# Moving the row normalisation of each MoE unit from ScalarE to GpSimd in a one-core attention and mixture-of-experts kernel

## The chip, the core and the metric

The kernel runs on one core of a Trainium2 chip. The metric is the device time of one execution in microseconds (us); lower is better. A core has TensorE (PE in the rows; its weight loads are PEld), VectorE (DVE), ScalarE (ACT), GpSimd (POOL) and SyncE (SP, which issues most DMAs here). Each engine works through its own instructions in the order in which they are written, and they wait for one another only through semaphores. So an instruction that waits holds back everything written behind it on its engine.

## The reference

Input is `x` of 32 sequences x 256 tokens x 128 features, float32. With `ln` the layer norm without scale and shift, the reference computes

```python
x = x + ln(attention(ln(x), wqkv, wo))       # causal linear attention, 16 heads of 8
x = x + ln(ffn(ln(x)))                       # four MoE layers, one after another

# one MoE layer: 4 experts, top 2 per token
probs = softmax(x @ rw + rb);  vals, idx = top_k(probs, 2);  vals = vals / vals.sum(-1)
xhat  = (x - mean(x)) * rsqrt(var(x) + 1e-5)
h_e   = gelu((xhat * g_e + b_e) @ w1_e + b1_e)       # 128 -> 512
y_e   = h_e @ w2_e + b2_e                            # 512 -> 128
x     = x + sum over the two chosen experts of vals_e * y_e
```

The change is about `xhat` of the four MoE layers.

## The kernel before, in words

The first part (up to about 405 us of the profiled span) is the attention. It also routes the tokens for the first MoE layer and scatters their rows to a table in HBM (`regions`), sorted by the pair of experts that they chose. On GpSimd this routing is `a_choose`, `a_place` and `a_rows_out` (four indirect DMAs of 128 rows).

The second part is the four MoE layers. The tokens of a layer are cut into units of 512 rows (four blocks of 128 rows). A layer has 21 units: 16 main units, whose rows all chose the same two experts, and 5 joining units of one expert each, for the rows that are left over. Half of TensorE's work for an expert is a chunk, 128 of the 512 hidden features. A main unit is 8 chunks and a joining unit is 4. In a layer the order is 11 main units, 5 joining units, 5 main units. The rows of those last main units get the results of the joining units added by VectorE ("joined sums", L1514), which it does between the other work of the units around the change of layer. There are 84 units and 592 chunks in all.

One unit goes through the engines so:

- SyncE loads the 512 rows from `regions` into one of ten buffers `row` (line `rows_in`).
- VectorE computes mean and variance of the rows: `stats(n)`, L1483 and L1488, into `pmv`.
- GpSimd computes the reciprocal deviation `prs` and the negated mean times it `pnmr`: `rstd(n)`, four instructions on 128x4 values, L1268 to L1273, the third one a power.
- ScalarE computes `xh = row * prs + pnmr`: `normed(n)`, L1382, four instructions of 128x128, one for each block of rows.
- TensorE transposes `xh` into PSUM (`x_transposes(n)`, L1822), ScalarE writes the high part `xTh` (L1389), VectorE the remainder `xTl` (L1493).
- For each chunk TensorE does three matmuls with w1 (L1835 to L1837), ScalarE the gelu `hg` (L1398). For each two chunks ScalarE writes the high part `hh` (L1404) and VectorE the remainder `hl = hg - hh` (L1477, both inputs in SBUF). TensorE does three matmuls with w2 per chunk (L1849 to L1851), ScalarE takes the sum out as `yb` (L1410).
- TensorE turns `yb` to tokens and adds the router's columns (`y_tokens`, L1868, in the last layer L1866). VectorE adds them into `row` and `nrow` (L1540, L1544), chooses the experts of the next layer (L1552 to L1573), ScalarE does one tanh (L1367), and VectorE finds the places of the rows (L1580 to L1585; the update of `base`, L1583, frees the PSUM bank that `y_tokens` wants next).
- GpSimd copies the row numbers (`identify`, L1294), writes the gates (L1303, L1304) and the places (L1308) and scatters the new rows with four indirect DMAs (`rows_out`, L1312).
- In the last layer VectorE and GpSimd compute a final layer norm's values (`last_rstd`, L1279 to L1284), ScalarE applies it (`last_normed`, L1417), and GpSimd adds the rows to the output with four indirect DMAs (`add_to_output`, L1321).

The order of the work is written out by hand. Each engine has one loop over `j`, in which a step stands for two chunks of TensorE, and the number beside a call says how far it runs ahead of or behind TensorE. `n = BEGINS.get(2 * (j + 10))` calls `rstd(n)` ten steps before unit `n` begins; ScalarE calls `normed(n)` with `j + 7`; TensorE does `x_transposes(n)` 14 chunks, seven steps, before the unit begins. Within a step GpSimd's order is: `rstd`, `identify`, `gates` and `rows_out`, `add_to_output`, `last_rstd`. A main unit is four steps and a joining unit two.

Of the kernel before, what the change touches and what calls it, by code (L numbers as in the profile page):

```python
# [8 lines left out]
ALU = mybir.AluOpType  # L9
# [67 lines left out]
def sandwich_kernel(nc, x, wqkv, wo, router_w, router_b, ln_g, ln_b, w1, b1, w2, b2, out):  # L77
    ctx = ExitStack()
    with ctx:
# [90 lines left out]
        def wait(eng, signal, count):  # L170
            if count > 0:
                eng.wait_ge(signal, count)
# [856 lines left out]
        with exp:  # L1029
# [57 lines left out]
            def blk(b):  # L1087
                return slice(b * P, (b + 1) * P)
# [172 lines left out]
            def _(pool):  # L1261
                g = nc.gpsimd

                def rstd(n):
                    pool.wait_ge(p_mv, n + 1)
                    wait(pool, p_xh, n - 1)
                    q = n % 2
                    g.tensor_tensor(ve[q][:], mv[q][:, :, 1], epsc[:], ALU.add).then_inc(p_ve, 1)  # L1268
                    g.tensor_scalar(ngm[q][:], mv[q][:, :, 0], -1.0, None, ALU.mult)
                    pool.wait_ge(p_ve, n + 1)  # L1270
                    g.tensor_tensor(rs[q][:], ve[q][:], half[:], ALU.pow).then_inc(p_rs, 1)
                    pool.wait_ge(p_rs, n + 1)
                    g.tensor_tensor(nmr[q][:], ngm[q][:], rs[q][:], ALU.mult).then_inc(p_nm, 1)  # L1273

                def last_rstd(m):
# [7 lines left out]
                    pool.wait_ge(f_rs, n + 1)  # L1283
                    g.tensor_tensor(fnmr[:], fngm[:], frs[:], ALU.mult).then_inc(f_nm, 1)  # L1284

                def prior_rows_out(r):
                    wait(pool, s_scat[r % 2], r // 2 * NB * 16)

# [42 lines left out]
                g.memset(joined_of[:], 0.0).then_inc(s_ir, 1)  # L1331
                pool.wait_ge(s_ir, 1)
                a_choose(pool, NT - 2)
                for n in range(3):
                    rstd(n)
                a_rows_out(pool, NT - 3, range(NB))
                a_place(pool, NT - 2)
                a_choose(pool, NT - 1)
                rstd(3)
                a_rows_out(pool, NT - 2, range(NB))  # L1340
                a_place(pool, NT - 1)
                a_rows_out(pool, NT - 1, range(NB))
                for j in range(TOTAL // 2 + 14):
                    n = BEGINS.get(2 * (j + 10))
                    if n is not None and n > 3:
                        rstd(n)
                    m = ENDS.get(2 * (j - 4))
                    if main(m):
                        identify(m)
                    m = ENDS.get(2 * (j - 8))  # L1350
                    if routed(m):
                        gates(tile_of(m) + NT)
                        rows_out(tile_of(m) + NT, layer(m) + 1)
                    if last_layer(m):
                        add_to_output(m)
                    m = ENDS.get(2 * (j - 7))
                    if last_layer(m):
                        last_rstd(m)

            @block.scalar  # L1360
            def _(act):
# [11 lines left out]

                def split_w2(w):
                    a.activation(wst2[:, 0:F], wr2[:], ACT.Identity).then_inc(s_whigh, 1)

                def normed(n):
                    act.wait_ge(p_nm, n + 1)
                    wait(act, p_xT_ps, n - 1)
                    q = n % 2  # L1380
                    for b in range(NB):
                        last = a.activation(xh[q][:, blk(b)], row[n % ROWBUFS][:, b, 0:D], ACT.Identity, scale=rs[q][:, b:b + 1], bias=nmr[q][:, b:b + 1])  # L1382
                    last.then_inc(p_xh, 1)

                def x_high(n):
                    act.wait_ge(p_xT_ps, n + 1)
# [45 lines left out]
                a.activation(arow[(NT - 1) % AROWS][:, :, D:LW], ps_q[:, 0:NB * L * E].rearrange("p (b e) -> p b e", b=NB),  # L1432
                             ACT.Identity).then_inc(z_lu, 1)
                first_counts(NT - 2)
                normed(0)
                x_high(0)
                normed(1)
                gelu(0)
                gelu(1)
                for j in range(TOTAL // 2 + 10):  # L1440
                    if j < TOTAL // 2:
                        high(j)
                        for c in range(2):
                            if 2 * j + 2 + c < TOTAL:
                                gelu(2 * j + 2 + c)
                    n = BEGINS.get(2 * (j + 4))
                    if n is not None and n:
                        x_high(n)
                    if j >= 4 and j % 2 == 0 and (j - 4) // 2 < H:
                        y_out((j - 4) // 2)  # L1450
                    m = ENDS.get(2 * (j - 8))
                    if routed(m):
                        tanh(tile_of(m) + NT)
                    if last_layer(m):
                        last_normed(m)
                    n = BEGINS.get(2 * (j + 7))
                    if n is not None and n > 1:
                        normed(n)
                    if j == 6:
                        first_counts(NT - 1)  # L1460
                    for half_way in range(2):
                        n = BEGINS.get(2 * (j - 2 * half_way))
                        if n is not None and layer(n) + 1 < L and n % NU in SPLIT_AT:
                            w = (layer(n) + 1) * E + n % NU // 4 - 1
                            if half_way:
                                split_w2(w)
                            else:
                                split_w1(w)
# [452 lines left out]
```

## Time and profile before

| | us |
|---|---|
| median of three runs | 1578.39 (1576.26 to 1583.17) |
| the profiled execution | 1576.51 |
| its span | 1574.6 |

| engine | busy us (share of the span) | instructions |
|---|---|---|
| PE | 1389.8 (88%) | 11037 |
| DVE | 1233.7 (78%) | 3763 |
| ACT | 1117.9 (71%) | 1979 |
| POOL | 850.5 (54%) | 1535 |

The profile is of one execution. TensorE's matmuls are pipelined and the ends of their rows are modelled: rows of 0.39 us follow one another every 0.23 us, so gaps in front of a row say more than its busy sum. A row of the timeline is start, duration, engine, line, operation, tiles; "x4" merges four in a row; the bracket behind it is the time for which the engine stood idle before, and what ended that. The mean clock that was granted to TensorE is 0.95 of full speed.

### The profile page before, as it was taken

Reading aid. Unit: us, or ns where it says so; the run is one execution under the profiler, and the core shown is the slowest. Engines: PE = TensorE matmul, PEld = TensorE weight load, DVE = VectorE, ACT = ScalarE, POOL = GpSimd, SP = SyncE. Lnnn points to the kernel's source line nnn. Section 1 sums busy time; section 2 is a strip of 40 time slices with the busy share of each in tenths; the row PEclk is TensorE's granted clock in tenths of the full one; section 3 lists DMA queues with packets and bytes.
Section 4 is the critical chain, followed back from the end, with each engine's and each line's share of the span. In section 5 each row is a group of like instructions: output and inputs, shape, how many; then the busy total and the mean of one; then the engine's idle time right before and its main releaser. Section 6 shows DMA issues by size and latency. Waiting matters only on the chain.

```text
span 1574.6 us, 36962 instructions
## 1 busy us (share of the span) xinstructions
PE 1389.8 (88%) x11037; PEld 1086.1 (69%) x11037; DVE 1233.7 (78%) x3763; ACT 1117.9 (71%) x1979; POOL 850.5 (54%) x1535
## 2 busy tenths in 40 slices
PE   6999999998679998999899999989989998888991
PEld 4666566566557877777787777778877776776770
DVE  6988788887358888788888878888887888677782
ACT  4444344442467898878788888778988788899881
POOL 2246556677665565345355534445563346787456
PEclk9998898998689999999999999999999999999995
DMA  7964565641657877665787766668766757886642
GB/s 280 400 264 137 220 245 201 232 169 31 167 163 223 250 228 212 194 180 169 211 251 227 221 184 200 180 192 262 228 214 181 213 170 199 214 206 159 178 105 21
DMA packets 181109, 314.11 MB, mean 199 GB/s; under 512 B 37568, under 2 KB 117808, under 8 KB 180528
## 3 DMA queue, kind: packets, MB, share of 16 engines
q1 hardware_dynamic: 159408, 288.27, 58.3%
q0 software_dynamic: 21504, 23.48, 6.4%
q8 instruction: 91, 1.49, 0.4%
q14 instruction: 106, 0.87, 0.2%
HBM read 205.20 MB, written 113.72 MB: 203 GB/s over the span
## 4 chain that ended last, share of the span: by engine, by line
PE 36%; issue 13%; DVE 12%; ACT 9%; POOL 4%; POOLq 0%; ACTq 0%; DVEq 0%
PE ps_h L1835 5%; PE ps_h L1837 5%; PE ps_h L1836 5%; PE ps_q L1868 5%; PE ps_y L1849 4%; PE ps_y L1851 4%; PE ps_y L1850 4%; ACT xh L1382 3%; ACT hh L1404 3%; DVE row L1540 2%; PE ps_t L1822 1%; DVE pbn L1483 1%; DVE hl L1477 1%; DVE row L1514 1%; POOL out_dram L1321 1%
## 5 line engine op out<-in xcount | busy, mean ns | idle before, releaser
L1398 ACT ACTIVATE hg<-ps_h,bb 128x512 f32<-128x512 f32 x592 | 387.7, 686 | 158.1 <-PE ps_h L1837 156.5
L1477 DVE TENSOR_TENSOR hl<-hg,hh 128x1024 fp32r<-128x1024 f32 x296 | 360.6, 1219 | 164.4 <-ACT hh L1404 164.3
L1404 ACT ACTIVATE hh<-hg 128x1024 fp32r<-128x1024 f32 x296 | 313.4, 1059 | 2.4
L1312 POOL DMA_INDIRECT regions<-nrow,posi x192 | 226.6, 1180 | 85.3 <-issue 47.9
L1835 PE MATMUL ps_h<-xTh,w1b 128*128 128x512 f32 x592 | 255.7, 432 | 8.4 <-ACT hg L1398 6.8
L1837 PE MATMUL ps_h<-xTh,w1b 128*128 128x512 f32 x592 | 234.9, 397 | 0.0
L1849 PE MATMUL ps_y<-hh,w2b 128*128 128x512 f32 x592 | 234.3, 396 | 0.0
L1836 PE MATMUL ps_h<-xTl,w1b 128*128 128x512 f32 x592 | 234.3, 396 | 0.0
L1851 PE MATMUL ps_y<-hh,w2b 128*128 128x512 f32 x592 | 233.3, 394 | 0.0
L1850 PE MATMUL ps_y<-hl,w2b 128*128 128x512 f32 x592 | 232.2, 392 | 0.0
L1868 PE MATMUL ps_q<-ir,yb 128*128 128x140 f32 (+2 forms) x888 | 138.8, 288 | 66.4 <-DVE base L1583 42.2
L1868 PEld LDWEIGHTS ps_q<-ir,yb 128*128 128x128 f32 x888 | 120.0, 192 | 94.7 <-issue 59.1
L1268 POOL TENSOR_TENSOR pve<-pmv,epsc 128x4 f32<-128x4 f32 x84 | 35.5, 423 | 213.7 <-DVE pmv L1488 213.6
L1382 ACT ACTIVATE xh<-row,pnmr,prs 128x128 f32<-128x128 f32 x336 | 138.0, 489 | 11.0 <-POOL pnmr L1273 11.0
L1837 PEld LDWEIGHTS ps_h<-xTh,w1b 128*128 128x128 f32 x592 | 113.0, 191 | 25.5
L1835 PEld LDWEIGHTS ps_h<-xTh,w1b 128*128 128x128 f32 x592 | 113.2, 191 | 24.9 <-ACT hg L1398 8.1
L1850 PEld LDWEIGHTS ps_y<-hl,w2b 128*128 128x128 f32 x592 | 112.5, 190 | 25.3
L1851 PEld LDWEIGHTS ps_y<-hh,w2b 128*128 128x128 f32 x592 | 112.2, 190 | 25.3
L1849 PEld LDWEIGHTS ps_y<-hh,w2b 128*128 128x128 f32 x592 | 112.4, 190 | 24.7
L1321 POOL DMA_INDIRECT out_dram<-fin,fidi x64 | 103.4, 1615 | 43.6 <-ACT fin L1417 23.9
L1836 PEld LDWEIGHTS ps_h<-xTl,w1b 128*128 128x128 f32 x592 | 113.7, 192 | 15.0
L1410 ACT ACTIVATE yb<-ps_y,bb 128x512 f32<-128x512 f32 x148 | 102.0, 689 | 2.8 <-PE ps_y L1851 2.7
(280 smaller groups left out, 2630.2 us busy)
## 6 DMA issues: line engine op xcount, KB each, us to landing
w1b<-w_split SPq DMA_DIRECT2D x148, 512.0 KB, 4.1
w2b<-w_split SPq DMA_DIRECT2D x148, 512.0 KB, 4.6
regions<-zero SPq DMA_DIRECT2D x14, 4326.0 KB, 24.6
row<-regions SPq DMA_DIRECT2D x84, 294.0 KB, 4.4
w_split<-wst SPq DMA_DIRECT2D x32, 512.0 KB, 5.1
wr<-in_L_ffn_w_dram SPq DMA_DIRECT2D x32, 256.0 KB, 4.8
regions<-regions SPq DMA_DIRECT2D x24, 294.0 KB, 4.3
x<-in_L_attn_x_dram SPq DMA_DIRECT2D x16, 256.0 KB, 3.1
```

The lines of the kernel that those rows point to most:

```text
L1312: g.indirect_dma_start(out=regions[layer % 2], out_offset=bass.IndirectOffsetOnAxis(ap=posi[r % 2][:, b:b + 1], axis=0), in_=nrow[r % 2][: ...
L1382: last = a.activation(xh[q][:, blk(b)], row[n % ROWBUFS][:, b, 0:D], ACT.Identity, scale=rs[q][:, b:b + 1], bias=nmr[q][:, b:b + 1])
L1398: a.activation(hg[c // 2 % PAIRS][:, c % 2 * TILE:(c % 2 + 1) * TILE], ps_h[c % BANKS][:], ACT.Gelu, bias=bb[h % BBUFS][:, c % FC:c % FC + ...
L1404: a.activation(hh[j % PAIRS][:], hg[j % PAIRS][:], ACT.Identity).then_inc(hi, 1)
L1477: v.tensor_tensor(hl[n][:], hg[n][:], hh[n][:].bitcast(F32), ALU.subtract).then_inc(lo, 1)
L1835: mm(o[:], w[:, high], xTh[n % 2][:], start=True, stop=False)
L1836: mm(o[:], w[:, high], xTl[n % 2][:], start=False, stop=False)
L1837: mm(o[:], w[:, low], xTh[n % 2][:], start=False, stop=True).then_inc(s1, 1)
L1849: mm(y[:], w[:, high], hh[j][:, cols_], start=k == 0, stop=False)
L1850: mm(y[:], w[:, high], hl[j][:, cols_], start=False, stop=False)
L1851: last = mm(y[:], w[:, low], hh[j][:, cols_], start=False, stop=k == FC - 1)
L1868: last = mm(o, y, ir[:, 0:width(n)], start=True, stop=True)
```

## The change

`normed(n)` becomes a function of GpSimd. It computes the same with four `tensor_scalar` (multiply by `prs`, add `pnmr`) in place of four activations, and waits for the same two things: `pnmr` of this unit, and that TensorE has transposed unit `n - 2`, whose buffer it writes. GpSimd's loop calls it at `j + 8`, right behind the place of `rstd`; ScalarE's loop no longer has it. For the first four units the calls stand between the routing steps of the last token tiles.

```diff
@@ GpSimd
+                def normed(n):
+
+                    pool.wait_ge(p_nm, n + 1)
+                    wait(pool, p_xT_ps, n - 1)
+                    q = n % 2
+                    for b in range(NB):
+                        last = g.tensor_scalar(xh[q][:, blk(b)], row[n % ROWBUFS][:, b, 0:D], rs[q][:, b:b + 1], nmr[q][:, b:b + 1], ALU.mult, ALU.add)
+                    last.then_inc(p_xh, 1)
...
                 a_choose(pool, NT - 2)
-                for n in range(3):
+                for n in range(2):
                     rstd(n)
+                    normed(n)
+                rstd(2)
                 a_rows_out(pool, NT - 3, range(NB))
+                normed(2)
                 a_place(pool, NT - 2)
                 a_choose(pool, NT - 1)
                 rstd(3)
+                normed(3)
                 a_rows_out(pool, NT - 2, range(NB))
...
                     n = BEGINS.get(2 * (j + 10))
                     if n is not None and n > 3:
                         rstd(n)
+                    n = BEGINS.get(2 * (j + 8))
+                    if n is not None and n > 3:
+                        normed(n)
@@ ScalarE
-                def normed(n):
-                    act.wait_ge(p_nm, n + 1)
-                    wait(act, p_xT_ps, n - 1)
-                    q = n % 2
-                    for b in range(NB):
-                        last = a.activation(xh[q][:, blk(b)], row[n % ROWBUFS][:, b, 0:D], ACT.Identity, scale=rs[q][:, b:b + 1], bias=nmr[q][:, b:b + 1])
-                    last.then_inc(p_xh, 1)
...
                 first_counts(NT - 2)
-                normed(0)
                 x_high(0)
-                normed(1)
...
-                    n = BEGINS.get(2 * (j + 7))
-                    if n is not None and n > 1:
-                        normed(n)
```

On ScalarE, in the middle of the MoE part, before the change:

```order
L1404 ACTIVATE hh<-hg 128x1024
L1398 ACTIVATE hg<-ps_h,bb 128x512 x2
L1382 ACTIVATE xh<-row,pnmr,prs 128x128 x4
L1404 ACTIVATE hh<-hg 128x1024
L1398 ACTIVATE hg<-ps_h,bb 128x512 x2
```

The four `xh` stand between two gelus and the `hh` that VectorE's remainder waits for; after the change nothing stands there.

On GpSimd, where a layer's joining units are prepared, before the change (two `rstd`, the scatter of an earlier unit's rows, the next `rstd`):

```order
L1273 TENSOR_TENSOR pnmr<-pngm,prs 128x4
L1294 COPY nrow<-row 128x4
L1303 TENSOR_SCALAR nrow<-th 128x4
L1304 TENSOR_SCALAR nrow<-th 128x4
L1308 TENSOR_SCALAR posi<-posf 128x4
L1312 DMA regions<-nrow,posi 52736x147 x4
L1268 TENSOR_TENSOR pve<-pmv,epsc 128x4
L1269 TENSOR_SCALAR pngm<-pmv 128x4
L1271 TENSOR_TENSOR prs<-pve,half 128x4
L1273 TENSOR_TENSOR pnmr<-pngm,prs 128x4
```

And after the change (line numbers are those of the changed kernel, where L1303 is `identify` and L1321 the scatter):

```order
L1273 TENSOR_TENSOR pnmr<-pngm,prs 128x4
L1292 TENSOR_SCALAR xh<-row,prs,pnmr 128x128 x4
L1303 COPY nrow<-row 128x4
L1312 TENSOR_SCALAR nrow<-th 128x4
L1313 TENSOR_SCALAR nrow<-th 128x4
L1317 TENSOR_SCALAR posi<-posf 128x4
L1321 DMA regions<-nrow,posi 52736x147 x4
L1268 TENSOR_TENSOR pve<-pmv,epsc 128x4
L1269 TENSOR_SCALAR pngm<-pmv 128x4
L1271 TENSOR_TENSOR prs<-pve,half 128x4
L1273 TENSOR_TENSOR pnmr<-pngm,prs 128x4
L1292 TENSOR_SCALAR xh<-row,prs,pnmr 128x128 x4
```

Four new instructions stand ahead of the scatter of each main unit. Where units are joining ones, `rstd` of the next unit comes between a unit's own `rstd` and its `xh`, and a whole scatter can too. In a stretch of main units `xh` comes right behind the `rstd` of its own unit.

## Rows read from the trace of the kernel before

**Rows 1.** The page, parts 1 and 5 (busy us; mean ns of one; idle before).
```profile
PE 1389.8 (88%) x11037; PEld 1086.1 (69%) x11037; DVE 1233.7 (78%) x3763; ACT 1117.9 (71%) x1979; POOL 850.5 (54%) x1535
L1382 ACT ACTIVATE xh<-row,pnmr,prs 128x128 f32<-128x128 f32 x336 | 138.0, 489 | 11.0 <-POOL pnmr L1273 11.0
```
**Rows 2.** Windows: stretch, its length, busy us of PE, PEld, DVE, ACT, POOL, clock, DMA.
```profile
450.00:1250.00 800.00, 732.73 (x3814) 604.46 (x3815) 659.90 (x2085) 658.41 (x1102) 389.07 (x606) 0.98 0.70 209
1335.00:1450.00 115.00, 100.28 (x477) 80.58 (x476) 82.13 (x257) 108.00 (x190) 87.85 (x110) 0.99 0.80 199
```
**Rows 3.** Timeline of PE, 983.5 to 1029 us: the transposes, one waiting row.
```profile
999.59 0.60 PE L1822 MATMUL ps_t<-ident,xh 128*128 128x128 f32 x4
1005.58 0.93 PE L1868 MATMUL ps_q<-ir,yb 128*128 128x136 f32 x6 [1.74 <-DVE base L1583]
1015.07 0.60 PE L1822 MATMUL ps_t<-ident,xh 128*128 128x128 f32 x4
1028.62 0.60 PE L1822 MATMUL ps_t<-ident,xh 128*128 128x128 f32 x4
```
**Rows 4.** Chain of waits, 961 to 977 us: start, length, what.
```profile
961.82 1.25 ACT xh L1382 x3
963.07 0.96 ACT hh L1404
```
**Rows 5.** Chain of waits, 440 to 1575 us: shares by line.
```profile
by line: issue 17.2%; PE ps_h L1835 7.2%; PE ps_h L1837 7.1%; PE ps_h L1836 7.0%; PE ps_q L1868 6.6%; PE ps_y L1849 6.2%; PE ps_y L1851 6.2%; PE ps_y L1850 6.1%; ACT xh L1382 3.9%; ACT hh L1404 3.7%; DVE row L1540 2.2%; PE ps_t L1822 2.0%; 
```
**Rows 6.** Who waited for whom, 961 to 977 us: total, times, longest.
```profile
DVE hl L1477 <- ACT hh L1404: 1.6, 1, 1.6
```
**Rows 7.** POOL's groups by line and form: busy us, mean ns.
```profile
L1271 POOL TENSOR_TENSOR prs<-pve,half 128x4 f32<-128x4 f32 x84 | 88.4, 1053 | 0.0
L1304 POOL TENSOR_SCALAR nrow<-th 128x4 f32<-128x4 f32 x48 | 9.0, 188 | 0.0
L495 POOL COPY ir<-ident 128x128 f32<-128x128 f32 x1 | 0.3, 285 | 0.0
```
**Rows 8.** Timeline of POOL, 404 to 410 us, one routing step.
```profile
407.64 0.38 POOL L258 TENSOR_SCALAR a_cc<-a_mm 128x64 f32<-128x64 f32 x1
```
**Rows 9.** Timeline of DVE, 846.8 to 849 us.
```profile
847.37 1.19 DVE L1477 TENSOR_TENSOR hl<-hg,hh 128x1024 fp32r<-128x1024 f32 x1
```
**Rows 10.** Timeline of POOL, 840 to 864 us.
```profile
847.53 1.09 POOL L1268 TENSOR_TENSOR pve<-pmv,epsc 128x4 f32<-128x4 f32 x1 [7.03 <-DVE pmv L1488]
849.90 0.20 POOL L1273 TENSOR_TENSOR pnmr<-pngm,prs 128x4 f32<-128x4 f32 x1
...
858.98 0.22 POOL L1268 TENSOR_TENSOR pve<-pmv,epsc 128x4 f32<-128x4 f32 x1
...
860.50 0.20 POOL L1273 TENSOR_TENSOR pnmr<-pngm,prs 128x4 f32<-128x4 f32 x1
```
**Rows 11.** Timeline of DVE: the same operation at two times of the attention.
```profile
221.90 0.69 DVE L583 TENSOR_TENSOR qcumk<-qT,cumk 128x512 f32<-128x512 f32 x1
340.12 0.78 DVE L583 TENSOR_TENSOR qcumk<-qT,cumk 128x512 f32<-128x512 f32 x1
```
**Rows 12.** Timeline of POOL, 340 to 341 us.
```profile
340.04 0.31 POOL L285 TENSOR_TENSOR a_tq<-counted,base 128x64 f32<-128x64 f32 x1
```
**Rows 13.** Timeline of PE, 862 to 896 us: transposes of units 12 and 16 (layer 1).
```profile
863.07 0.60 PE L1822 MATMUL ps_t<-ident,xh 128*128 128x128 f32 x4
...
894.20 0.60 PE L1822 MATMUL ps_t<-ident,xh 128*128 128x128 f32 x4
```
**Rows 14.** Timeline of POOL, 1387 to 1407 us, in the last layer.
```profile
1388.21 0.20 POOL L1284 TENSOR_TENSOR fnmr<-fngm,frs 128x4 f32<-128x4 f32 x1
...
1390.89 1.66 POOL L1321 DMA_INDIRECT out_dram<-fin,fidi  x1 [2.35 <-ACT fin L1417]
```
**Rows 15.** Timeline of ACT, 1388 to 1403 us.
```profile
1388.44 1.65 ACT L1417 ACTIVATE fin<-nrow,fnmr,frs 128x128 f32<-128x128 f32 x4 [0.44 <-POOL fnmr L1284]
...
1402.80 1.65 ACT L1417 ACTIVATE fin<-nrow,fnmr,frs 128x128 f32<-128x128 f32 x4 [0.48 <-POOL fnmr L1284]
```
**Rows 16.** Timeline of ACT, 459 to 462 us, and of PE, 465 us.
```profile
459.73 1.65 ACT L1382 ACTIVATE xh<-row,pnmr,prs 128x128 f32<-128x128 f32 x4 [6.45 <-POOL pnmr L1273]
465.00 1.06 PE L1822 MATMUL ps_t<-ident,xh 128*128 128x128 f32 x4
```

## The prediction

> **What bounds the kernel now.** I read the page's busy shares first. TensorE is the busiest engine (88%), then VectorE and ScalarE, and GpSimd has the most room (54%) [rows 1]. A share over the whole span hides that stages differ, so the busy time by stretch comes next. In the 800 us of the first three MoE layers PE is busy for 732.7 us, DVE for 659.9, ACT for 658.4 and POOL for 389.1. In the last layer, 1335 to 1450 us, it is ACT that is nearly full (108.0 of 115) and POOL goes up to 87.9 [rows 2].
>
> Then the timeline of PE, one unit at a time, marked by the transposes. Two kinds of main unit show. From 1015.07 to 1028.62 a unit takes 13.55 us and PE waits for nothing: it is bound by TensorE, and no relief elsewhere can shorten it. From 999.59 to 1015.07 a unit takes 15.48 us, and inside it PE stands idle for 1.74 us in front of `y_tokens`, waiting for VectorE's `base` [rows 3]. This is the kind in which VectorE also adds joined sums. I count 15 of it in the four layers (the last and the first four of a layer around each of three changes of layer, twelve with an idle time of 1.69 to 1.76 us, and one unit behind the joining ones in each of three layers with 1.8).
>
> The chain of waits says what the late `base` hangs on: ACT does the four `xh`, then `hh` [rows 4], and DVE had been idle for 1.6 us until that `hh` came [rows 6]. From there the chain runs through VectorE's list (statistics, choice of experts, joined sums, places) to `base`, to PE, to the next gelu and back to `xh`: a circle of one unit's length in which the 1.65 us of `xh` is a link. Over the whole second part `xh` has 3.9% of the chain's 1135 us, 44 us [rows 5]. That is the most that this change can take out of the chain. It isn't all in one place: some 28 units have `xh` on the chain.
>
> **What is removed from ScalarE.** 336 activations of 489 ns, 138.0 us busy (they overlap, four take 1.65 us) [rows 1, 16]. Its worth is read stage by stage:
>
> - The units that are bound by PE, or by the tables at a change of layer, more than half of the 84: nothing.
> - The 15 joined-sum units: `hh` comes up to 1.6 us sooner, DVE's idle time of 1.6 us goes [rows 6], and PE's floor of 13.6 us is 1.9 us below the 15.48 [rows 3]. DVE then has hardly any idle time left and is what is late next. Gain up to 1.6 us each; 24 us.
> - Other units with `xh` on the chain (around the joining units, the rest of the 44 us): 1.5 us per layer for three layers, 4.5 us, since most of their waits are for VectorE's tables.
> - The start of the second part: ACT stood for 6.45 us in front of `xh` of unit 4, because the `pnmr` was behind GpSimd's last scatters, with gelus of earlier units queued behind that wait [rows 16]. The wait moves to GpSimd and the gelus go on. But GpSimd has two or three `normed` more in front of unit 4, and the transposes at 465.00 come some 2 to 4 us later. I take this as even, within 5 us either way.
>
> **What is added to GpSimd.** 336 `tensor_scalar` of 128x128 with two scalars from SBUF. The trace has none of this form. Its bounds: below, a copy of 128x128 at 285 ns; above, the power at 1053 ns on 128x4, which is mostly arithmetic [rows 7]. Nearest are the `tensor_scalar` of 128x64 at 380 ns [rows 8] and that of 128x4 at 188 ns [rows 7]. The 128x64 one is a comparison, and with the slope between the two (3.2 ns an element) 128x128 would be 0.58 us; by the copy's, 0.29. I take 0.38, the 128x64 row as it stands, so 1.5 us for a unit.
>
> To this comes waiting. In the rows of 847 us POOL's first `rstd` operation takes 1.09 us, and ends just behind the `hl` that DVE started before it at 847.37 [rows 9, 10]; such a 128x4 operation alone takes 0.2 us, like the `pnmr` of the same rows. So a GpSimd operation that starts while VectorE reads two SBUF inputs is held until that one is done. `hl` runs for a third of the time, so a `normed` of four meets it most times: I add 0.7 us, together 2.2 us a unit.
>
> In stretches of main units this is hidden: `pnmr` is ready 14 to 16 us before the transposes (of unit 12 at 13 us: 850.10 to 863.07 [rows 10, 13]), and POOL is busy for about half of the time [rows 2].
>
> Not hidden is the stretch of the joining units. There a unit is only four chunks, `normed(n)` stands behind `rstd(n + 1)`, and scatters of 8.9 us (850.1 to 858.98 [rows 10]) come between. Following the new order for unit 12: `pnmr` at 850.10, `normed(11)` to 852.3, the scatter to 861.2, `rstd(13)` of 1.7 us (858.98 to 860.70 [rows 10]) to 862.9, `normed(12)` to 865.1. PE wants it at 863.07 [rows 13]: 2 us late. Per pair of joining units POOL has 8.9 + 2 x 1.7 + 2 x 2.2 = 16.7 us to do, and PE goes through a pair in (894.20 - 863.07) / 2 = 15.6 us [rows 13]. It stays behind by about 2 us and no more, as the last scatter of the stretch is followed by main units. Price: 2 us in each of the first three layers, 6 us.
>
> In the last layer GpSimd and ScalarE already wait for each other: `fin` waits 0.44 us for `fnmr`, POOL waits 2.35 us for `fin`, and the distance of two `fin`, 14.36 us, is GpSimd's round [rows 14, 15]. So the relief of ACT (94% busy [rows 2]) brings nothing here: POOL is the bound next to it. `normed` falls into the 2.35 us that POOL waits for `fin`, and its 2.2 us fit just about; what stands behind is the output scatter, and through the next `fnmr` ScalarE itself. At the joining units of this layer the room isn't there. Price: 4 us.
>
> The port works both ways. `normed` begins some 2 us behind VectorE's `pmv`, when DVE is in the choice of experts, `hl` and the joined sums, of the very units whose `base` is late. What the trace has of the effect on DVE is small: `qcumk` took 0.78 us with a GpSimd operation of 128x64 started 0.08 us before it, and 0.69 without [rows 11, 12]. Four operations, each twice as long, at 0.1 us: 0.4 us in each of 15 units, 6 us.
>
> The Trainium skill has a harder rule here, on the page SBUF — State Buffer, in the part on the two sides of the memory: VectorE and GpSimd share a port pair under an exclusive lock, and of a VectorE instruction with two SBUF inputs and a GpSimd instruction that reads SBUF, the one that starts second is fully blocked. For GpSimd held by VectorE this trace agrees (1.09 us). For VectorE held by GpSimd it shows only the 0.09 us. What it would do here is the second rival.
>
> **The sum.** 24 + 4.5 gained, 6 + 4 + 6 lost: 12.5 us net, from the profiled execution's 1576.5 to 1564. That execution is 1.9 us below the median shown, 1578.4; with it, 1566. I state 1564, between the two the lower, since the start may give a little. For the likeliest case alone the range is 1552 to 1571.
>
> **The rivals.**
>
> 1. GpSimd becomes the bound around the joining units and in the last layer. This ends slower. Place: the stretch worked out above. Price: with the slope's 0.58 us, and 0.8 us of waiting, a `normed` is 3.1 us. A pair then takes POOL 18.5 us against 15.6; unit 12 is late by 2 + 2 x 0.9 = 3.8 us, and unit 16, six `normed` and two and a half pairs on, by some 2 + 6 x 0.9 = 7.4. Four layers: 30 us. In the last layer some seven main units exceed the 2.35 us by 0.8 us: 6 us. The start adds 4. With the gain of 28.5 less 6 for the port that is 17.5 slower, 1594. It decides from about 0.48 us an operation, where loss and gain meet. For it speaks that scalars from SBUF have to be fetched; against it the copy of 285 ns.
> 2. The port takes back the gain. In the joined-sum unit each of the four operations, at the 0.38 us, holds a VectorE operation of two SBUF inputs for most of its length: 4 x 0.35 = 1.4 us of the 1.6, in 15 units 21 us rather than 6. Then the sum is 28.5 - 31 = 2.5 us slower, 1579: no change. Against it stands the 0.09 us. By the lock of the Trainium skill's page this is what would come.
> 3. The operations are cheap, near 0.29 us, and the joining stretch keeps its room: 28.5 - 6 + 2 for the start, 24 us faster, 1552 or a little lower.
>
> **How the numbers follow.** Forecast 0.45, rival 1 0.20, rival 2 0.20, rival 3 0.15. A measurement of this kernel can tell about 0.5%, 8 us, from no change. Rival 3 and nine tenths of the forecast are beyond it on the faster side (0.55); rival 2 and the rest of the forecast within (0.24), a part of rival 1 being small too but its rest slower: 0.21. The range goes from 1543 (rival 3 with the start's 5 us and some more of the 44 us) to 1590, most of the way to rival 1.
>
> **What the profile will show.** If I am right: a joined-sum unit between two transposes takes 14.1 to 14.5 us where it took 15.48, and the DVE wait for `hh` in it is gone or below 0.5 us; main units without joined sums stay at 13.6. GpSimd's `xh` group has a mean of 350 to 550 ns with waiting. ACT is near 62% of the span and POOL near 64%. PE waits on `xh` in front of L1822 at units 12 to 16, one to three us a layer. In the last layer the distance of two `fin` stays at 14.4. Wrong in the main step: joined-sum units that stay at 15.4 with VectorE's small operations spread out (rival 2). Wrong in the size: waits of PE for `xh` of more than 5 us a layer (rival 1), or none (rival 3).

## The result

The changed kernel takes 1570.5 us (median of 19 runs, 1561.2 to 1575.5). The kernel before took 1578.4 beside it (19 runs, 1569.2 to 1587.4). The ratio is 0.9955, with a 95% interval of 0.9937 to 0.9974: faster by 0.45%, 7 us, where 14 were forecast. The profiled execution took 1569.3 us, with a span of 1567.2, and the profiles below are of it. The same two rows of the page as in [rows 1]:

```profile
PE 1402.8 (90%) x11037; PEld 1099.1 (70%) x11037; DVE 1247.6 (80%) x3763; ACT 1012.2 (65%) x1643; POOL 1072.3 (68%) x1871
L1292 POOL TENSOR_SCALAR xh<-row,prs,pnmr 128x128 f32<-128x128 f32 x336 | 223.6, 696 | 5.4
```

ScalarE lost 106 us of busy time and GpSimd took on 222. Only 7 us of this show in the time. By stretch, as in [rows 2]:

```profile
450.00:1250.00 800.00, 749.37 (x3869) 619.17 (x3868) 681.47 (x2118) 591.38 (x876) 571.15 (x869) 0.98 0.71 212
1335.00:1450.00 115.00, 96.20 (x440) 77.00 (x440) 77.01 (x233) 89.12 (x141) 100.59 (x142) 0.93 0.70 176
```

In the first three layers PE is busy for 749.4 of 800 us where it was for 732.7: more work in the same time. In the last layer it is the other way. PE has 96.2 busy us where it had 100.3, its clock is 0.93 and not 0.99, and GpSimd is busy for 100.6 of 115 us.

For a ledger I took the time between the transposes of successive units, in each kernel. Units have the numbers 0 to 83, 21 a layer. The first column is the kernel before in us; the others are the difference to it.

| units | before | changed | joins | none | both | own place | constants |
|---|---|---|---|---|---|---|---|
| 0 to 5, start | 72.3 | -5.1 | -4.7 | -9.6 | +1.9 | -4.7 | -7.3 |
| 5 to 11, 24 to 32, 45 to 53, main | 326.1 | -5.7 | -5.7 | -8.5 | +1.3 | -5.0 | -5.6 |
| 18 to 24, 39 to 45, 60 to 66, joined sums | 264.0 | -14.7 | -14.7 | -16.1 | +1.4 | -14.7 | -13.6 |
| 11 to 18, joining units, layer 0 | 73.9 | +3.9 | -0.9 | -4.1 | +1.0 | +2.9 | -0.2 |
| 32 to 39, the same, layer 1 | 71.6 | +3.4 | -0.4 | -2.3 | +5.7 | +2.2 | -1.2 |
| 53 to 60, the same, layer 2 | 72.0 | +3.1 | +0.4 | -1.1 | +3.2 | +3.5 | +0.5 |
| 66 to 74, last layer, main | 118.7 | -2.0 | -1.8 | -0.6 | +0.3 | +11.8 | -2.4 |
| 74 to 81, last layer, joining | 70.1 | +10.0 | +0.2 | -2.2 | +10.9 | +6.7 | +1.5 |

("Changed" sums to -7.1. The other columns are the experiments below: joining units on ScalarE, nobody normalises, both engines do, GpSimd's own place, constants.)

So the change earned 27 us and gave back 20, in the stretches of joining units, half of it in the last layer alone. Each column is one execution, though. The run on the start, below, has the changed kernel's code from unit 6 on, and its four joining stretches came out at +1.7, +2.6, +0.6 and +10.0. The 10 us of the last layer came again; the 10.4 of the first three layers were 4.9 there. Each is read from its rows.

**The gain in joined-sum units**, TensorE's timeline from 975 to 1017 us, beside [rows 3]:

```profile
975.01 0.60 PE L1825 MATMUL ps_t<-ident,xh 128*128 128x128 f32 x4
979.73 0.93 PE L1871 MATMUL ps_q<-ir,yb 128*128 128x136 f32 x6 [0.45 <-DVE base L1586]
989.21 0.60 PE L1825 MATMUL ps_t<-ident,xh 128*128 128x128 f32 x4
993.96 0.93 PE L1871 MATMUL ps_q<-ir,yb 128*128 128x136 f32 x6 [0.47 <-DVE base L1586]
1003.45 0.60 PE L1825 MATMUL ps_t<-ident,xh 128*128 128x128 f32 x4
...
1016.92 0.60 PE L1825 MATMUL ps_t<-ident,xh 128*128 128x128 f32 x4
```

The unit took 15.48 us and takes 14.20 and 14.24. The one behind it is the kind that TensorE bounds: 13.47 us where it was 13.55. PE's wait for `base` went from 1.74 to 0.45. The waits of the same stretch, beside [rows 6]:

```profile
DVE hl L1480 <- ACT hh L1412: 0.3, 1, 0.3
```

VectorE had waited 1.6 us for `hh`. Now it waits 0.3.

**The loss at the joining units.** First GpSimd, from layer 1's first joining units on:

```profile
847.89 0.97 POOL L1321 DMA_INDIRECT regions<-nrow,posi  x1 [0.30 <-issue]
848.88 0.22 POOL L1268 TENSOR_TENSOR pve<-pmv,epsc 128x4 f32<-128x4 f32 x1
...
850.58 2.84 POOL L1292 TENSOR_SCALAR xh<-row,prs,pnmr 128x128 f32<-128x128 f32 x4
853.57 0.20 POOL L1268 TENSOR_TENSOR pve<-pmv,epsc 128x4 f32<-128x4 f32 x1
...
855.21 2.79 POOL L1292 TENSOR_SCALAR xh<-row,prs,pnmr 128x128 f32<-128x128 f32 x4
...
859.61 1.12 POOL L1321 DMA_INDIRECT regions<-nrow,posi  x1 [0.81 <-POOL posi L1317]
```

GpSimd hardly pauses: a scatter ends, then come `rstd` and `xh` of one unit, `rstd` and `xh` of the next, and then the next scatter. Where it had waited 7.03 us for `pmv` at 847.53 [rows 10], it now comes late. What that delays is seen in VectorE's timeline:

```profile
854.37 0.36 DVE L1543 SCALAR_TENSOR_TENSOR row<-ps_q,row 128x136 f32<-128x136 f32 x1 [2.59 <-DMA regions<-nrow,posi]
...
1131.78 0.36 DVE L1543 SCALAR_TENSOR_TENSOR row<-ps_q,row 128x132 f32<-128x132 f32 x1 [3.84 <-DMA regions<-nrow,posi]
```

and then in TensorE's:

```profile
853.47 0.66 PE L1825 MATMUL ps_t<-ident,xh 128*128 128x128 f32 x4 [0.43 <-POOL xh L1292]
...
855.37 0.70 PE L1871 MATMUL ps_q<-ir,yb 128*128 128x136 f32 x4 [1.24 <-issue]
```

The `row` update waits on `s_scat`: there are two `nrow` tables, and before VectorE may overwrite one, the scatter from it must have landed. The scatters are issued behind `xh`, so they land later, and VectorE is held for 2.6 and 3.8 us. By the code TensorE may write `ps_q` again only behind this update; it stands for 1.24 us and goes on when VectorE's `nrow` of 854.65 is done. PE's direct wait for `xh` is the small one (0.43 here, 0.31 and 0.60 in the other two layers). Over 450 to 1335 us the waits of VectorE on this scatter, before and after:

```profile
DVE row L1540 <- DMA regions<-nrow,posi: 5.2, 3, 2.0
```
```profile
DVE row L1543 <- DMA regions<-nrow,posi: 13.4, 5, 3.8
```

**The clock in these stretches.** The wait is only a part of it. The windows of layer 1's stretch, units 32 to 39, before and changed (the clock is the third column from the right):

```profile
855.50:927.11 71.61, 63.87 (x342) 52.43 (x341) 58.63 (x188) 61.50 (x106) 42.34 (x61) 1.00 0.71 224
845.33:920.36 75.03, 68.70 (x341) 56.05 (x340) 58.73 (x186) 52.55 (x79) 58.41 (x94) 0.93 0.69 212
```

TensorE has the same matmuls and is busy for 4.8 us longer. In the four joining stretches the mean granted clock was 0.98, 1.00, 1.00 and 1.00 before and is 0.93, 0.93, 0.98 and 0.87 now. Of the 10.4 us of the first three layers, 5.9 lie in the unit in which VectorE is held, unit 12 of each layer, from its transposes to the next ones (2.0, 1.7 and 2.2 us longer, clock 0.83, 0.82 and 0.84 where it was 1.00). The other 4.5 lie in unit 17 of each layer, the second behind the joining ones. Here it is in layer 0, in the changed kernel and in the run on the start:

```profile
625.96:643.54 17.58, 15.41 (x70) 12.37 (x69) 13.16 (x39) 11.95 (x18) 11.65 (x16) 0.90 0.58 166
631.92:647.66 15.74, 13.81 (x70) 11.15 (x69) 12.74 (x38) 11.96 (x18) 9.79 (x13) 1.00 0.68 193
```

In every run of this document this unit takes 15.5 to 16.4 us at a clock of 1.00 and 17.1 to 18.1 at 0.90 or 0.91. One of the slow ones is in the kernel in which nobody normalises (17.14 us in layer 2). So this part comes and goes between executions, and it isn't GpSimd's lateness alone. Nor does VectorE's wait on the scatter give the loss by itself: in the run on the start it sums to 15.1 us, with 4.9 us lost in the three stretches.

**The last layer.** GpSimd, ScalarE, VectorE and TensorE, each from its timeline from 1398 to 1419 us:

```profile
1398.96 1.55 POOL L1330 DMA_INDIRECT out_dram<-fin,fidi  x1 [0.30 <-issue]
...
1402.23 1.73 POOL L1292 TENSOR_SCALAR xh<-row,prs,pnmr 128x128 f32<-128x128 f32 x4
...
1405.41 0.20 POOL L1284 TENSOR_TENSOR fnmr<-fngm,frs 128x4 f32<-128x4 f32 x1
```
```profile
1405.65 1.65 ACT L1425 ACTIVATE fin<-nrow,fnmr,frs 128x128 f32<-128x128 f32 x4 [6.24 <-POOL fnmr L1284]
```
```profile
1408.27 1.33 DVE L1480 TENSOR_TENSOR hl<-hg,hh 128x1024 fp32r<-128x1024 f32 x1 [7.52 <-ACT hh L1412]
```
```profile
1404.02 0.65 PE L1825 MATMUL ps_t<-ident,xh 128*128 128x128 f32 x4 [1.25 <-POOL xh L1292]
1410.48 0.66 PE L1869 MATMUL ps_q<-ident,yb 128*128 128x128 f32 x2 [5.80 <-issue]
```

GpSimd issues the four output scatters and then does `rstd`, `xh` and `last_rstd`, in this order. The value `fnmr` comes at 1405.6. ScalarE stood for 6.24 us in front of `fin`, with `hh` and the gelus queued behind it. VectorE, whose next operation is `hl`, stood for 7.52 us in front of that `hh`, with the update that frees `ps_q` behind it. PE then had 5.80 us with nothing to do. And this costs a second time:

```profile
1404.70:1410.40 5.70, 0.00 (x0) 0.00 (x0) 2.10 (x4) 4.72 (x9) 5.36 (x12) 0.59 0.00 0
1410.50:1416.20 5.70, 5.70 (x15) 4.55 (x16) 3.69 (x13) 3.93 (x6) 4.79 (x4) 0.52 0.63 133
1416.20:1422.00 5.80, 5.80 (x31) 4.84 (x30) 4.57 (x14) 3.86 (x6) 5.72 (x11) 1.00 0.68 167
```

These are windows again. In the idle time the granted clock is 0.59, and in the 5.7 us after it 0.52, the lower of TensorE's two levels (1.2 GHz), with 15 matmuls. In the next 5.8 us it is 1.00 again, with 31. By the chain a matmul of this stretch takes 0.43 us and then 0.23: thirteen of them at 0.2 us more are 2.6 of the 10 us lost here. Over the whole stretch, units 74 to 81, the clock is 0.87 where it was 1.00, so this gap isn't the only one that is paid twice.

### The profile page after: what moved, and what is told of

It reads as the page before. It is cut to its first block, busy times and chain, and to the rows that moved or that the text cites. A ratio compares the mean times of both kernels' runs of the same rounds, so it can differ in the third digit from the quotient of the medians.

```text
span 1567.2 us, 36962 instructions
## 1 busy us (share of the span) xinstructions
PE 1402.8 (90%) x11037; PEld 1099.1 (70%) x11037; DVE 1247.6 (80%) x3763; ACT 1012.2 (65%) x1643; POOL 1072.3 (68%) x1871
## 4 chain that ended last, share of the span: by engine, by line
PE 38%; DVE 13%; issue 12%; POOL 7%; ACT 4%; DMA 0%; POOLq 0%; DVEq 0%; ACTq 0%
PE ps_h L1838 5%; PE ps_h L1840 5%; PE ps_h L1839 5%; PE ps_y L1852 5%; PE ps_y L1854 5%; PE ps_y L1853 5%; PE ps_q L1871 5%; POOL out_dram L1330 2%; PE ps_t L1825 2%; DVE row L1543 2%; DVE hl L1480 2%; DVE pbn L1486 1%; ACT hh L1412 1%; DVE row L1517 1%; POOL xh L1292 1%
## 5 line engine op out<-in xcount | busy, mean ns | idle before, releaser
L1406 ACT ACTIVATE hg<-ps_h,bb 128x512 f32<-128x512 f32 x592 | 394.3, 683 | 247.6 <-PE ps_h L1840 246.3
L1480 DVE TENSOR_TENSOR hl<-hg,hh 128x1024 fp32r<-128x1024 f32 x296 | 364.4, 1231 | 109.1 <-ACT hh L1412 108.3
L1321 POOL DMA_INDIRECT regions<-nrow,posi x192 | 230.1, 1198 | 84.6 <-issue 45.7
L1838 PE MATMUL ps_h<-xTh,w1b 128*128 128x512 f32 x592 | 258.8, 437 | 1.5 <-DVE xTl L1496 1.4
L1840 PE MATMUL ps_h<-xTh,w1b 128*128 128x512 f32 x592 | 237.7, 402 | 0.0
L1292 POOL TENSOR_SCALAR xh<-row,prs,pnmr 128x128 f32<-128x128 f32 x336 | 223.6, 696 | 5.4
L1871 PEld LDWEIGHTS ps_q<-ir,yb 128*128 128x128 f32 x888 | 122.0, 193 | 72.3 <-issue 46.7
L1840 PEld LDWEIGHTS ps_h<-xTh,w1b 128*128 128x128 f32 x592 | 114.5, 193 | 26.4
L1330 POOL DMA_INDIRECT out_dram<-fin,fidi x64 | 106.0, 1657 | 36.6 <-issue 20.4
L1838 PEld LDWEIGHTS ps_h<-xTh,w1b 128*128 128x128 f32 x592 | 115.5, 195 | 17.6 <-DVE xTl L1496 1.8
```

What stands on the lines that cost most here:

```text
L1292: last = g.tensor_scalar(xh[q][:, blk(b)], row[n % ROWBUFS][:, b, 0:D], rs[q][:, b:b + 1], nmr[q][:, b:b + 1], ALU.mult, ALU.add)
L1321: g.indirect_dma_start(out=regions[layer % 2], out_offset=bass.IndirectOffsetOnAxis(ap=posi[r % 2][:, b:b + 1], axis=0), in_=nrow[r % 2][: ...
L1406: a.activation(hg[c // 2 % PAIRS][:, c % 2 * TILE:(c % 2 + 1) * TILE], ps_h[c % BANKS][:], ACT.Gelu, bias=bb[h % BBUFS][:, c % FC:c % FC + ...
L1480: v.tensor_tensor(hl[n][:], hg[n][:], hh[n][:].bitcast(F32), ALU.subtract).then_inc(lo, 1)
L1838: mm(o[:], w[:, high], xTh[n % 2][:], start=True, stop=False)
L1840: mm(o[:], w[:, low], xTh[n % 2][:], start=False, stop=True).then_inc(s1, 1)
```

## The experiments

My theory after the result: the gain in joined-sum units is real, what GpSimd does at the memory port hardly hurts VectorE, and the losses come from GpSimd being late in the stretches of joining units. The rivals were: the port costs VectorE a part of the gain, or the losses are TensorE's wait for `xh` alone. All times are ratios to the kernel before, run on the same chip beside each (17 runs with a median of 1576.9 for the first four, 21 with 1574.7 for the rest).

**Joining units back on ScalarE.** Units 11 to 17 of each layer are normalised by ScalarE, in its old place, all others by GpSimd.

```diff
+ON_ACT = {n for n in range(N) if 11 <= n % NU <= 17}
@@ GpSimd, normed(n)
+                    if n in ON_ACT:
+                        return
@@ ScalarE, called at BEGINS.get(2 * (j + 7)) as before
+                def normed(n):
+                    if n not in ON_ACT:
+                        return
...
+                        last = a.activation(xh[q][:, blk(b)], row[n % ROWBUFS][:, b, 0:D], ACT.Identity, scale=rs[q][:, b:b + 1], bias=nmr[q][:, b:b + 1])
```

> As the changed kernel, but in every layer the units 11 to 17 (the five joining ones and the two behind them) are normalised by ScalarE again, at its old place; all other units stay with GpSimd. Theory A (the loss lies in GpSimd's order around the joining units: the transposes of unit 12 wait for xh, the scatters and the final layer norm's values come late): from the transposes of unit 11 to those of unit 18 the changed kernel took 3.9, 3.4 and 3.1 us longer than before in the first three layers and 10.0 us in the last; all of it comes back, so 18 to 20 us below the changed kernel's 1570, near 1551. Rival (the loss there is contention for SBUF, which any GpSimd normalisation in the layer brings): less than half comes back, 1562 or more.

Measured: 1550.7 us (6 runs, 1542.1 to 1552.4), ratio 0.9822 (0.9787 to 0.9857), as expected. The column "joins" of the ledger keeps the 14.7 us of the joined-sum units, and the losses of +3.9, +3.4, +3.1 and +10.0 have become -0.9, -0.4, +0.4 and +0.2. The waits of ScalarE for `fnmr` from 1300 to 1480 us, in the changed kernel and in this one:

```profile
ACT fin L1425 <- POOL fnmr L1284: 10.9, 4, 6.2
```
```profile
ACT fin L1443 <- POOL fnmr L1291: 1.9, 3, 0.8
```

VectorE's wait for the scatter, 13.4 us in the changed kernel, is 1.7 here, and the clock of the four stretches is back at 0.98, 1.00, 0.98 and 0.98.

**Nobody normalises.** TensorE transposes the raw rows, so the result is another one; VectorE's joined sums wait for the transposes in place of `xh`.

```diff
@@ GpSimd: normed(n) and its calls are gone
@@ TensorE, x_transposes(n)
-                    pe.wait_ge(p_xh, n + 1)
+                    pe.wait_ge(p_nm, n + 1)
-                        last = nc.tensor.transpose(ps_t[:, blk(b)], xh[n % 2][:, blk(b)], ident[:])
+                        last = nc.tensor.transpose(ps_t[:, blk(b)], row[n % ROWBUFS][:, b, 0:D], ident[:])
```

> Removal alone: nobody normalises the rows; TensorE transposes the raw rows as soon as pnmr is there (the normalisation is left out of what is computed). It shows what ScalarE's relief is worth without any price on GpSimd. Theory A: a joined-sum unit takes 13.9 to 14.2 us (before 15.48, changed 14.24), as VectorE took no more than 0.1 us of harm from the port; the joining units lose nothing; in the last layer GpSimd's round of 14.4 us per main unit stays or comes down to PE's 13.8. Time near 1545. Rival (the port takes a good part of the gain in the changed kernel): joined-sum units at 13.6, 0.6 us below the changed kernel's, and the time below 1538.

Measured: 1528.5 us (6 runs, 1523.5 to 1540.7), ratio 0.9702 (0.9661 to 0.9742), 17 us below the expectation. What it was meant for is in its rows, TensorE's timeline between two joined-sum units:

```profile
950.74 0.60 PE L1809 MATMUL ps_t<-ident,row 128*128 128x128 f32 x4
...
964.86 0.60 PE L1809 MATMUL ps_t<-ident,row 128*128 128x128 f32 x4
```

The unit takes 14.12 us with no `xh` on any engine, and 14.24 with it on GpSimd. So the port costs such a unit 0.1 us, and 14.1 us are left of it without any `xh`. What the kernel gained beyond the expectation lies mostly in the start (-9.6) and the joining stretches (-7.5 and -2.2), where `xh` on ScalarE too had been on the path.

**Both.** ScalarE normalises as before, and GpSimd computes the same once more into a spare tile that nobody reads.

```diff
@@ GpSimd, normed(n)
-                        last = g.tensor_scalar(xh[q][:, blk(b)], ...
+                        last = g.tensor_scalar(xtwo[:, blk(b)], ...
@@ VectorE, joined_sum: waits for it before it overwrites row
+                        dve.wait_ge(p_two, n + 1)
```

> Addition alone: ScalarE normalises as before, and GpSimd computes the same four operations too, at the places of the changed kernel, into a spare tile that nobody reads. Theory A (the price is GpSimd's own order: scatters and final values come late around the joining units and in the last layer; nobody waits for xh here): main units without joined sums stay at 13.6, joined-sum units at 15.5 to 15.7, the first three layers' joining stretches lose 1 to 2 us each, the last layer 8 to 15, the start 3 to 6: near 1598. Rival (the port): joined-sum units rise to 16 or more and hl gets longer by over 0.1 us on average; over 1605.

Measured: 1603.2 us (6 runs, 1599.6 to 1605.0), ratio 1.0158 (1.0125 to 1.0192). TensorE waits for ScalarE's `xh` here, and the profile shows nobody waiting for GpSimd's. The joining stretches still lose 1.0, 5.7, 3.2 and 10.9 us (1 to 2 were expected in each of the first three, 8 to 15 in the last; the start lost 1.9 for 3 to 6). So the losses are not the wait for `xh`. They come with what stands behind it on GpSimd, the scatters and `fnmr`; VectorE's wait on the scatter is 10.3 us from 450 to 1335 us:

```profile
DVE row L1559 <- DMA regions<-nrow,posi: 10.3, 4, 3.4
```
```profile
ACT fin L1435 <- POOL fnmr L1286: 10.7, 8, 4.0
```

(the second from 1300 to 1480 us). A joined-sum unit takes 15.60 us, 0.12 more than in the kernel before: the port's price again.

**The start.** As the first experiment, with `ON_ACT = {n for n in range(N) if n < 6}`: only the first six units back on ScalarE.

> As the changed kernel, but the first six units are normalised by ScalarE at its old places. Theory: the changed kernel gained 7 us up to the transposes of unit 11, 5 of them behind unit 4, because ScalarE no longer stood for 6.45 us in front of xh of unit 4 with gelus behind it. Then this kernel loses 5 to 7 us against the changed one: 1576. Rival (the gain at the start comes from ScalarE's lower load in units 6 to 10 and from earlier row loads, not from the wait): within 2 us of the changed kernel's time.

Measured: 1578.3 us (12 runs, 1560.5 to 1583.6), ratio 1.0002 (0.9969 to 1.0034). The wait of [rows 16] is back:

```profile
460.81 1.65 ACT L1408 ACTIVATE xh<-row,pnmr,prs 128x128 f32<-128x128 f32 x4 [6.46 <-POOL pnmr L1280]
```

and the stretch from unit 4 to 5, 4.9 us shorter in the changed kernel, is 0.05 shorter here. So the start is worth about 5 us, most of what the change brings in sum. The profiled execution itself took 1570.2 us, no more than the changed kernel: its first three joining stretches were 5.5 us shorter, as said below the ledger. The 5 us rest on the stretch and on the medians of the two kernels, not on that one time.

**The own place.** GpSimd normalises a unit right behind its own `rstd`, at `j + 10`, and not behind the `rstd` of the unit after it at `j + 8`.

```diff
@@ GpSimd's loop, behind rstd(n)
-                    n = BEGINS.get(2 * (j + 8))
-                    if n is not None and n > 3:
                         normed(n)
```

> As the changed kernel, but GpSimd's loop calls normed(n) at once behind rstd(n), not two steps later; so around the joining units no rstd of the next unit and no scatter comes between. The work is the same. Theory B (what costs there is the amount of GpSimd's work ahead of the scatters and of fnmr: VectorE waits for scattered rows, ScalarE for fnmr): nothing much comes back, the stretch from unit 11 to unit 18 stays 2.5 us or more above before in each of the first three layers and 8 us or more in the last; time 1566 to 1574. Theory C (the step of the prediction: xh of unit 12 is late because it stands behind the next rstd and a scatter): most of the 3.1 to 3.9 us a layer comes back, and time is 1561 or less.

Measured: 1580.2 us (12 runs, 1572.6 to 1585.3), ratio 1.0027 (0.9996 to 1.0057), slower than the 1566 to 1574 expected. The losses of the joining stretches stay (15.3 us for 20.4); GpSimd has just as much to do before a scatter. And in the main units of the last layer it is 13.8 us worse than the changed kernel (+11.8 for -2.0). There `xh` now stands in front of an earlier `last_rstd`:

```profile
ACT fin L1423 <- POOL fnmr L1284: 20.0, 10, 4.9
```

**Constants for the two scalars.** GpSimd does `row * 1.0 + 0.0` at the same place, so no scalars are read from SBUF and the rows go on without normalisation.

```diff
-                        last = g.tensor_scalar(xh[q][:, blk(b)], row[n % ROWBUFS][:, b, 0:D], rs[q][:, b:b + 1], nmr[q][:, b:b + 1], ALU.mult, ALU.add)
+                        last = g.tensor_scalar(xh[q][:, blk(b)], row[n % ROWBUFS][:, b, 0:D], 1.0, 0.0, ALU.mult, ALU.add)
```

> As the changed kernel, but the four tensor_scalar of GpSimd multiply by the constant 1 and add the constant 0 in place of the two scalars from SBUF (the rows go on without normalisation). It shows what one operation costs by itself and whether fetching the scalars costs. Undisturbed, one took 0.44 us in the changed kernel. If the fetch costs, it is 0.29 to 0.36 here; if not, 0.42 to 0.45. Time then 1560 to 1568 in the first case, 1570 in the second.

Measured: 1551.3 us (2 runs, 1549.6 and 1552.9), ratio 0.9843 (0.9775 to 0.9912), well below the expectation. The instructions of the line (min/median/max ns), in the changed kernel and in this one:

```profile
L1292 POOL TENSOR_SCALAR xh<-row,prs,pnmr x336: 437/450/2026, 412.8 to 1490.6; 128x128 f32<-128x128 f32 x168
```
```profile
L1292 POOL TENSOR_SCALAR xh<-row x336: 287/298/1769, 418.3 to 1473.9; 128x128 f32<-128x128 f32 x168
```

A unit has 0.6 us less in four instructions and, by the means of 696 and 455 ns, 1.0 us less with the waiting. That turns the losses of the four joining stretches from 20.4 us into 0.6. With an instruction of 0.44 us GpSimd is late there, with 0.29 it isn't. VectorE's wait for the scatter is 7.9 us here, and the clock of the stretches is 0.98, 1.00, 0.98 and 0.95.

**The last layer alone.** `ON_ACT = {n for n in range(N) if n >= 3 * NU and 11 <= n % NU <= 17}`.

> As the changed kernel, but units 11 to 17 of the last layer alone are normalised by ScalarE. Theory A: these seven units are half of the loss: the stretch from unit 11 to 18 of the last layer took 10 us longer in the changed kernel than before, and all of it comes back, so 1560 to 1561. Rival: the loss of the last layer is that of the layers before it carried on; then under 4 us come back.

Measured: 1558.3 us (10 runs, 1556.5 to 1566.6), ratio 0.9905 (0.9872 to 0.9938). The joining stretch of the last layer goes from +10.0 to -1.4, and the three others stay lossy at +2.8, +6.7 and +3.1. The 6.7 for 3.4 is the same code in another execution: a single joining stretch varies by 3 us between profiles. So the last layer's loss is its own and not carried on from the layers before.

**A version faster than both kernels.** Units 11 to 16 of each layer and unit 2 of the first on ScalarE; unit 17 stays on GpSimd.

> A candidate for the best version: units 11 to 16 of every layer with ScalarE, and unit 2 of the first layer too, whose pnmr is there long before ScalarE comes to it, so that GpSimd is 1.8 us sooner at its last scatters of the first routing. Compared with the run that gave units 11 to 17 back (1550.7): 1 to 3 us less from the start, unit 17 makes no difference: 1548 to 1550. Rival: unit 17 matters (its scatters lie right behind it): 1552 or more.

Measured: 1544.2 us (6 runs, 1539.9 to 1551.8), ratio 0.9811 (0.9765 to 0.9857). It is 1.9% faster than the kernel before. The 1548 to 1550 of the expectation were set beside the first experiment's 1550.7, and by the ratios (0.9822 there) these runs don't separate the two.

## Why the prediction was wrong about the losses

1. **PE-bound units gain nothing**: right. 13.55 us became 13.47. For the units around the joining ones 4.5 us were forecast. The stretches of main units gained 5.7 in sum, 3.1 of it in the unit ahead of the joining ones (14.67 became 13.67 in layer 0, and alike in the next two).
2. **Joined-sum units**, 24 less 6 for the port in 15 units: 14.7 us measured in the three groups, about 1.2 in each of twelve. The mechanism was right, and the unit (14.2) in the range given. The gain was sized by what `hh` was late (1.6), and it ends earlier: 14.12 us is what the unit takes with no `xh` at all. The last three of the 15, one in each layer behind the joining units, gained nothing and were counted wrongly: they take 15.61, 15.55 and 15.51 us before and 15.59, 15.57 and 17.14 with no `xh` at all, so `xh` wasn't what bounds them. The wait of 1.8 us that I counted there ends with ScalarE's `yb`, not with VectorE's `base`:

```profile
642.29 0.71 PE L1868 MATMUL ps_q<-ir,yb 128*128 128x140 f32 x4 [1.81 <-ACT yb L1410]
```

3. **The port**: 6 us forecast, about 1.5 measured (0.12 in twelve units, without `xh` 14.12 for 14.24 and with it twice 15.60 for 15.48). The remainder `hl`, VectorE's longest operation with two SBUF inputs, tells the same, by its groups of before and after:

```profile
L1477 DVE TENSOR_TENSOR hl<-hg,hh 128x1024 fp32r<-128x1024 f32 x296 | 360.6, 1219 | 164.4 <-ACT hh L1404 164.3
```
```profile
L1480 DVE TENSOR_TENSOR hl<-hg,hh 128x1024 fp32r<-128x1024 f32 x296 | 364.4, 1231 | 109.1 <-ACT hh L1412 108.3
```

   A mean of 12 ns more. It is mostly GpSimd that is held, up to 2026 ns for an instruction of 437, and these four took 3.65 us where four undisturbed ones take the 1.73 of 1402.23:

```profile
974.98 3.65 POOL L1292 TENSOR_SCALAR xh<-row,prs,pnmr 128x128 f32<-128x128 f32 x4
```

   By the rule of the Trainium skill, page SBUF — State Buffer, on the two sides of the memory, either engine should be fully blocked when it starts second. For GpSimd these runs agree. For VectorE the mean hides the cases that count: only 61 of the 296 `hl` start while an `xh` runs. Three of them, one with the `xh` beside it:

```profile
727.00 1.51 POOL L1292 TENSOR_SCALAR xh<-row,prs,pnmr 128x128 f32<-128x128 f32 x1
727.13 1.22 DVE L1480 TENSOR_TENSOR hl<-hg,hh 128x1024 fp32r<-128x1024 f32 x1
945.13 1.31 DVE L1480 TENSOR_TENSOR hl<-hg,hh 128x1024 fp32r<-128x1024 f32 x1
427.61 1.65 DVE L1480 TENSOR_TENSOR hl<-hg,hh 128x1024 fp32r<-128x1024 f32 x1 [1.02 <-ACT hh L1412]
```

   The 61 have a mean of 1.26 us for 1.22, 16 of them over 1.3, and the longest 1.65. At 727 us it is GpSimd that pays, though its row starts first. Which of two got the memory first the rows don't tell, so the rule itself is neither shown nor refuted for VectorE. What is refuted is the price that the second rival took from it, 1.4 us in a joined-sum unit: that unit gave 0.12.

4. **The start**, taken as even: it gave 5 us up to unit 5, shown by the experiment on the first six units. ScalarE's queue behind the 6.45 us of waiting [rows 16] was worth more than the later transposes. The forecast had the mechanism and took it as even, within 5 us, without working it out.
5. **The size of the operation**, 2.2 us a unit: it is 4 x 0.45, and with waiting 223.6 / 84 = 2.7. The mean of 350 to 550 ns with waiting that the profile was to show is 696. I took the 128x64 row of 0.38 for twice its size, though that is a comparison with no scalars to fetch. The point from which rival 1 was to decide, 0.48, is close above what came.
6. **The joining stretches of three layers**, 6 us forecast, 10.4 measured in the changed kernel's profile (4.9 and 12.7 in the two other executions of this code). This is the step that failed in kind. I asked when `xh` comes to TensorE (2 us late; it waited for 0.3 to 0.6). I didn't ask what stands behind `xh` on GpSimd: the scatters whose landing gives `nrow` back to VectorE, 13.4 us of waiting where there were 5.2. The run with both engines shows that the loss is there with nobody waiting for GpSimd's `xh`. And TensorE's clock, which fell to 0.93, 0.93 and 0.98 in these stretches, was no term of the sum.
7. **The last layer**, 4 us forecast, 8.0 measured (10.0 less 2.0). I had named its path (through the next `fnmr` ScalarE itself), and it is what happened, at the joining units. What failed is the size: one wait of 6.24 us for `fnmr`, and then the slow clock, 2.6 us behind that one gap, which was not in the sum. The distance of two `fin` was to stay at 14.4. Between main units it fell to 13.77 us, so ScalarE's relief did bring something in this layer, and at the joining units it rose to 20.1, 17.8, 18.1 and 17.1, where it was 15.5, 15.5, 15.1 and 15.7.

In sum, gain against forecast: 28.5 - 6 became 14.7 + 5.7 + 5.1 = 25.5, and the loss of 10 became 18.4. The gains came out within 3 us by luck: the joined-sum units brought less than forecast (14.7 for 24 - 6 = 18), and the start, which had no term, made up for it. The losses were off by 8 us, and that is why 12.5 us became 7. The range of 1543 to 1590 held, and that of the likeliest case (1552 to 1571) by half a microsecond. Rival 1 had the right place, and half of it came.

Open: whether the version with unit 2 on ScalarE beats the simpler one, and why TensorE's clock falls in a unit in one execution and not in the next. That fall is a good part of the 3 us by which a joining stretch differs between executions of the same code, 1.8 us in unit 17 above.

## What to carry to other kernels

When work moves to an engine that has room on average, follow what is queued behind it there: here the loss went by buffers given back (a scatter that frees `nrow`) and values handed on (`fnmr`), hardly by the moved result. Move it stage by stage, since the same four instructions gained 1.2 us in one kind of unit and lost 10 us in one stretch of another; a set of units that names the engine was 1.4% faster than moving all of them (ratios 0.9811 and 0.9955). And where a new wait leaves TensorE idle, read the granted clock of the stretch behind it too.

## What the runs showed of the hardware

- GpSimd's `tensor_scalar` on 128x128 float32 takes 437 to 450 ns with its two scalars from SBUF and 287 to 298 with constants: 0.15 us for fetching them.
- VectorE and GpSimd don't share their loss evenly in this kernel. GpSimd's instruction goes from 437 up to 2026 ns. VectorE's `hl` of 1.22 us goes up to 1.65, with a mean of 1.26 where it starts in a GpSimd instruction, and a unit bound by VectorE takes 0.12 us more in 14 to 15.
- After 5.8 us without a matmul TensorE ran at a granted clock of 0.52 for 5.7 us, at 0.43 us a matmul and not 0.23.
- The same 70 matmuls of a unit were busy for 13.8 us at a mean granted clock of 1.00 and for 15.4 at 0.90, and the unit took 15.7 and 17.6 us.
